# Layer 1's normalised chunks: three a slot in slots 14 and 15, one each in slots 16 and 17

## What was changed

Chunks 2 and 5 are scaled one slot earlier or in the same slot, so that six chunks are scaled in slots 14 and 15 instead of four; chunks 6 and 7 come two slots earlier, in 16 and 17. Their high and low parts move with them. `outputs_first`, which is true in a slot behind one that stands in `Z1_AT`, now ends with slot 18 instead of slot 20: in slots 19 and 20 VectorE reads a second product out of its bank behind the low part of a unit, not ahead of it.

```diff
-Z1_AT = {14: (0, 1), 15: (2, 3), 16: (4,), 17: (5,), 18: (6,), 19: (7,)}
+Z1_AT = {14: (0, 1, 2), 15: (3, 4, 5), 16: (6,), 17: (7,)}
```

## The program it belongs to

```python
def _L0_conv_ref(x, ...):          # 8 heads of 64 channels
    xn = group_norm(x, norm_w, norm_b)
    qkv = einsum('oc,bchw->bohw', qkv_w, xn) + qkv_b
    q, k, v = split(qkv.reshape(B * 8, 192, T), 3, axis=1)
    a = einsum('bts,bcs->bct', softmax(einsum('bct,bcs->bts', q * scale, k * scale)), v)
    return x + einsum('oc,bchw->bohw', proj_w, a) + proj_b
def _L1_conv_ref(x, ...):          # one head of 512 channels
    hn = group_norm(x, gn_gamma, gn_beta)
    q, k, v = conv1x1(hn, q_w, q_b), conv1x1(hn, k_w, k_b), conv1x1(hn, v_w, v_b)
    attn = softmax(einsum('bci,bcj->bij', q, k) * 512 ** -0.5)
    return x + conv1x1(einsum('bcj,bij->bci', v, attn), proj_w, proj_b)
```

## Where the time went without the edit

| what | value |
|---|---|
| median of 3 runs | 2767.26 us (2760.95 to 2768.02) |
| the profiled execution: its own time, its span | 2771.24 us, 2769.4 us |
| PE busy | 2588.0 us (93%) |
| DVE, ACT, POOL busy | 1848.4, 1836.0, 1238.5 us (67%, 66%, 45%) |
| mean granted clock of TensorE | 0.977 |
| chain of waits, by engine | PE 67%, DVE 14%, DMA 7%, ACT 6%, POOL 3% |

### Profiler output for the unedited kernel

The page is one execution under the profiler, slowest core; times in us unless marked ns, Lnnn a source line. Parts: engine busy times, 40 slices in busy tenths (PEclk is TensorE's granted clock), DMA queues, the critical chain, the costliest instruction groups (busy, mean ns, idle before and its releaser), DMA issues.

```text
span 2769.4 us, 60044 instructions
## 1 busy us (share of the span) xinstructions
PE 2588.0 (93%) x24704; PEld 1596.0 (58%) x24704; DVE 1848.4 (67%) x3456; ACT 1836.0 (66%) x2585; POOL 1238.5 (45%) x891
## 2 busy tenths in 40 slices
PE   8788899999999999999999999999999999999798
PEld 5455454665556654566545655565655656466546
DVE  4588667766767667675677767676676756776424
ACT  3757678666876678666786668766786667866341
POOL 3503674256632665236641566326652356414330
PEclk9878899999999999999999999999999999999899
DMA  6988897779778997789877897788967889778613
GB/s 197 177 145 177 157 189 142 154 149 190 146 148 160 172 186 137 138 164 180 173 141 156 156 190 147 147 157 178 176 141 138 167 175 177 138 127 155 150 24 77
DMA packets 1324529, 429.28 MB, mean 155 GB/s; under 512 B 1249120, under 2 KB 1297632, under 8 KB 1320800
## 3 DMA queue, kind: packets, MB, share of 16 engines
q1 hardware_dynamic: 1321616, 420.20, 77.5%
q10 hardware_dynamic: 2640, 5.24, 0.5%
HBM read 99.51 MB, written 23.07 MB: 44 GB/s over the span
## 4 chain that ended last, share of the span: by engine, by line
PE 67%; DVE 14%; DMA 7%; ACT 6%; issue 3%; POOL 3%; SPq 0%; ACTq 0%; DVEq 0%
PE work L681 37%; PE work L764 10%; PE scores L716 8%; PE scores L681 8%; DMA probs_t<-probs_hl 6%; DVE small L1050 5%; DVE probs_hl L1072 3%; ACT probs L911 2%; ACT probs_hl L925 2%; DVE work L1112 1%; PE work L870 1%; POOL probs_hl L1382 1%; DVE small L1055 1%; PE work L738 1%; POOL g L1387 1%
## 5 line engine op out<-in xcount | busy, mean ns | idle before, releaser
L911 ACT ACTIVATE probs<-scores,small 128x1024 f32<-128x1024 f32 x576 | 689.5, 1197 | 558.9 <-DVE small L1055 557.6
L1050 DVE TENSOR_REDUCE small<-scores 128x1 f32<-128x1024 f32 x576 | 700.4, 1216 | 459.2 <-PE scores L716 260.7
L1387 POOL TENSOR_TENSOR nat<-staging,nat 128x512 f16<-128x512 f32 x192 | 269.8, 1405 | 690.7 <-ACT nat L947 690.0
L1382 POOL TENSOR_TENSOR probs_hl<-probs,probs_hl 128x1024 f16<-128x1024 f32 x256 | 546.3, 2142 | 59.6 <-ACT probs_hl L925 58.6
L1072 DVE SCALAR_TENSOR_TENSOR probs_hl<-probs,small,probs_hl 128x1024 f16<-128x1024 f32 x320 | 455.3, 1423 | 17.5 <-ACT probs_hl L925 17.5
L716 PE MATMUL scores<-nat 64*128 64x512 f16 x3072 | 387.1, 386 | 33.3 <-ACT probs L911 32.2
L764 PE MATMUL work<-probs_t,nat 128*64 128x256 f16 x6144 | 373.3, 280 | 47.7 <-DMA probs_t<-probs_hl 47.5
L681 PE MATMUL work<-z,wqkv_pair 128*128 128x512 f16 x1536 | 359.6, 387 | 30.7 <-POOL z L1418 21.6
L764 PEld LDWEIGHTS work<-probs_t,nat 128*64 128x64 f16 x6144 | 342.5, 113 | 77.8 <-issue 47.0
L925 ACT ACTIVATE probs_hl<-probs,small 128x1024 f16<-128x1024 f32 x320 | 363.9, 1137 | 30.5 <-DVE small L1068 30.5
L681 PE MATMUL work<-probs_t,att_u 128*128 128x128 f16 x6144 | 355.8, 220 | 13.0 <-ACT staging L944 7.4
(11 more groups left out here) (119 smaller groups left out, 2600.8 us busy)
## 6 DMA issues: line engine op xcount, KB each, us to landing
wide<-w_wide SPq DMA_DIRECT2D x23, 1024.0 KB, 6.1
wide<-x SPq DMA_DIRECT2D x21, 1024.0 KB, 5.8
wqkv_pair<-w_pairs SPq DMA_DIRECT2D x31, 512.0 KB, 5.0
y<-x_z SPq DMA_DIRECT2D x28, 512.0 KB, 3.8
probs_t<-probs_hl SPq DMA_TRANSPOSE x576, 4.5
z_staging<-x SPq DMA_DIRECT2D x32, 256.0 KB, 3.9
wqkv_pair<-w_pairs SPq DMA_DIRECT2D x31, 256.0 KB, 3.9
att_u<-x SPq DMA_DIRECT2D x14, 512.0 KB, 4.8
```

The costliest lines, as they stand in the source:

```text
L911: nc.scalar.activation(probs32[k % P32_SLOTS], scores[:, k % BANKS0, :, :].rearrange("p a t -> p (a t)"), ACT.Exp, bias=exp_bias[:, k % BA ...
L1050: v.tensor_reduce(neg_max[:, k % BANKS0:k % BANKS0 + 1], scores[:, k % BANKS0, :, :], AX.XY, ALU.max, negate=True).then_inc(neg_max_done, 1)
L1382: g.tensor_tensor(probs_lo[k % BOTH_SLOTS], probs32[k % P32_SLOTS], probs_hi[k % BOTH_SLOTS], ALU.subtract).then_inc(lo_by_gpsimd, 1)
L1387: g.tensor_tensor(split_home(piece, 1), stg[:, STAGE_NO[piece] % 2, :], split_home(piece, 0), ALU.subtract).then_inc(split_done, 1)
```

## Forecast, written ahead of the run

VectorE, then ScalarE, was taken to hold the chain in slots 14 to 18, TensorE afterwards. The sum 8 x (1.5 - 0.7) = 6.4 us, less 2.8, gave 3.6 us more: 2771 us, range 2757 to 2783 us.

## Timing with the edit

Change in run time: +0.27%.

| | before | with the change |
|---|---|---|
| median | 2765.0 us (19 runs) | 2772.19 us (19 runs) |
| lowest to highest | 2757.52 to 2768.29 us | 2766.57 to 2778.49 us |
| ratio | 1 | 1.0027, 95% interval 1.0019 to 1.0034 |
| span of the profiled execution, mean granted clock | 2769.4 us, 0.977 | 2766.1 us, 0.982 |

The change costs 7.2 us of 2765, 0.27%. The two profiled executions stand the other way round, 2766.1 us against 2769.4 us. That is no contradiction: in the setup, ahead of 340 us, and at a few single places later, TensorE's granted clock fell to its lower level (half) at other moments in the one than in the other.

A forecast was written before the change was run, and what follows sets the result against it.

The forecast's parts named there:

- Which engine holds the chain: Slots 14 to 19: VectorE's casts hold the chain, then ScalarE's scaling, then TensorE from slot 19's second g piece on.
- The price of the two added casts: VectorE up to slot 17: seven casts instead of five add 1.2 to 2.0 us a period, estimated at 1.5.
- The 0.70 us of ScalarE: Slot 18: one chunk's scaling leaves the chain, taking 0.70 us off each of eight periods.
- The 2.8 us of TensorE's wait for GpSimd's low parts: TensorE's wait for GpSimd's low parts, 2.8 us in all, goes away.
- The later reading of the second product in slot 20: Slot 20: should cost little, since TensorE has queued g pieces then; left out of the sum.
- The other side: Slots 15, 16: casts cheap, staging waits shrink 12 us, to about 2753 us; chance of faster by over 0.3% 0.20.

## Looking back

### Why the prediction came out right, and which of its terms was too small

The measured outcome: 2772.2 us against 2765.0, slower by 0.27% (ratio 1.0027, 1.0019 to 1.0034). The main cause is that VectorE, which holds the chain in slots 15 to 17, casts seven chunks there instead of five, and that the added casts meet GpSimd's subtractions of the chunks just cast: in period 4 they took 1.25 us in slot 15 and 1.37 us in slot 16 instead of 0.42. Measured between the same matmuls of the two traces, TensorE came 10.6 us later to the second g piece of slot 19 in seven periods together, and 4.7 us of that came back by slot 23. With ScalarE's scalings alone moved, and the casts and low parts left where they were, the kernel was not slower (2762.4 us beside 2764.3).

The forecast of 2771 us lies 1.2 us from the measured median, and that is in good part luck. It was a base of 2767.3 us, the median of three runs, and 3.6 us more; the base came out 2.3 us lower in 19 runs, and the change cost twice the 3.6 us. The sign, the place and the small size were foreseen, the sum was not.

- Which engine holds the chain. The prediction said VectorE in slots 15 to 17, then ScalarE, then TensorE from the second g piece of slot 19 on. The chain of waits after runs the same way from the third cast of slot 15 on. In slot 14 it moved to ScalarE, whose three scalings in a row take 2.12 us of it in period 4; the third cast waited 0.05 us for the last of them. With this, the path held.
- The price of the two added casts, put at 1.5 us a period. This is the term that was too small. Up to the second g piece of slot 19 the period grew by 1.8 to 1.9 us in five periods and by 0.7 in two; with the 0.70 us given back by ScalarE that is 2.5 to 2.6 us, and 1.4, or 2.2 us on the mean. The prediction took a mean over the casts on the chain, 0.6 to 1.2 us each. But the mean hid two kinds: casts of 0.42 us, begun with GpSimd idle, and casts of up to 1.38 us, begun while GpSimd was running. The third cast of slot 15 was of the dear kind in five periods (1.25 us). In periods 3 and 6 the second cast was already dear before the change (1.24 us), and the third went through in 0.41. The third cast of slot 16 was dear in five periods (1.37 us); in periods 2 and 5 it took 0.65 us, and the unit's low part behind it rose from 1.27 to 1.92 us.
- The 0.70 us of ScalarE, taken off because a chunk's scaling leaves slot 18, where it lay on the chain. It was read rightly: TensorE's last wait for it fell from 1.40 to 0.70 us in period 4, and in the kernel with the scalings alone moved as well. That kernel's ratio was 0.9993 (0.9982 to 1.0003), less of a gain than eight times 0.7 us: some of the 0.7 us came back as longer waits of the pieces ahead.
- The 2.8 us of TensorE's wait for GpSimd's low parts, taken off in whole. The wait went, but it was one of the weight loads, and the matmuls gained only 0.5 us by it in seven periods. Another gain was not in the sum: the g piece that starts at 1411.99 us in period 4 came 0.51 us sooner in every period, 3.6 us in all. It did not with the scalings alone moved, and it did in the kernel before once the low parts were cut short, so it belongs to the low parts. With small steps beside them 4.7 us came back instead of 2.8, which offset a part of what the cast term missed (0.7 us a period, or 5 us in seven).
- The later reading of the second product in slot 20 was left out of the sum as cheap. With the rest of the change kept and this reading put back to its old place the time was 2770.0 us beside 2764.3, ratio 1.002 (1.0011 to 1.0029), and the seven periods were as long as with the change.
- The other side, that VectorE would take the casts at a low price and the waits for the g pieces' staging would shrink, did not come: those waits grew from 19.7 to 22.6 us.

That the subtractions are the greater part of the loss up to the g pieces is shown by a pair of kernels that both leave out 480 of the 512 columns of each low part in the periods of images 1 to 7: 2757.0 us with the change and 2755.5 us without it, both near 0.996 of the kernel before. In six periods of their traces the change cost 3.2 us up to the second g piece of slot 19, not 8.8. In all it cost 2.9 us there, not 4.8, since what the earlier low parts gave back goes with them; so a cost remains that is not the subtractions'. One other order of GpSimd's work was tried, in which it waits for all casts of a slot: the three casts of slot 15 took 1.22 us instead of 2.06, but the units' low parts and above all the single cast of slot 17 (1.11 us, not 0.42) took it back, and the time was 2774.9 us.

The Trainium skill, page "SBUF — State Buffer", section "Who interferes with whom", says that VectorE and GpSimd share one pair of ports, that casts can take it whole, that a VectorE instruction with two SBUF inputs contends with GpSimd's reads, and that whoever comes second is blocked until the first is done. The traces agree: casts took 0.42 us or up to 1.38 us; before and with the change every cast of layer 1's chunks in periods 1 to 7 that began while GpSimd was running ended 0.28 or 0.29 us behind it; and the low part, with two SBUF inputs, took 1.27 us or up to 2.25. The page also lists `tensor_reduce` as never contending on this chip, and the row maximum (L1050, which reads PSUM) kept its 1.2 us in every trace.

What stays open: with short subtractions 0.3 to 0.6 us a period remain. In period 4 it is 0.40 us up to the second g piece of slot 19, and the added casts' own 0.47 and 0.38 us (three casts in a row against two, both with short subtractions), less the 0.70 us given back by ScalarE, make 0.15 us of that; whether ScalarE's later start makes the rest was not tried apart. Where the last 1.3 of the 7.2 us lie is open too.

### What to carry to other kernels

Before more instructions are put into a slot, ask which engine holds the chain in that slot, and price the added instruction by the neighbour that it will meet, not by the mean: here a cast was 0.42 us alone and mostly 1.25 to 1.37 us as the third in a row, because each finished cast sets off a GpSimd subtraction that a later one meets. In the one case tried, delaying the neighbour moved the cost and did not remove it, since VectorE held the chain in the next slots too. It remains to try the work in slots where another engine holds the chain. When two profiled spans disagree with the medians, subtract the start times of the same instructions period by period: here none of the granted clock's dips fell into the stretches compared, and what the change did remained.

### What the runs showed of the hardware that was not expected

In five of the seven periods the first two of the three casts of slot 15 went through at 0.42 us each, although GpSimd's subtraction waited only for the first. By its record it started 0.26 us before the second cast ended, and the third cast then paid for it: it cost three times as much. In the other two periods the second cast began 0.71 us behind the first, with the subtraction already running, and it was the second that took 1.24 us and the third 0.41. So a cast's price hung on whether GpSimd was running when it began, not on its place in the row. GpSimd's median for these subtractions also rose, from 1.161 us before to 1.332 us with the change, so both engines lost while they ran side by side.
